# Moving Gelu, diagonals, roots, normalization and query splits between engines around an attention loop

### What does this kernel compute?

```python
x = x + tanh(g_xattn[0]) * align(ctx_1024, layernorm(x))             # dynamic time warping
x = x + tanh(g_ffn[0])   * memory(layernorm(x), w_q, keys, w_down, w_up)
x = x + tanh(g_xattn[1]) * attention(layernorm(x), ctx_1024, ctx_1024, Wq, bq, Wk, bk, Wv, bv, Wo, bo)
x = x + tanh(g_ffn[1])   * experts(layernorm(x), ...)                # 8 experts, top 2

# memory: 8 heads, one row of 8192 for each token and head
h = einsum('bnd,bnhkd->bnhk', x, w_down[indices])
h = gelu(h) * relu(scores)
return einsum('bnhk,bnhkd->bnd', h, w_up[indices])

# attention: 16 heads of 8, 1500 keys to a batch
attn = softmax(Q @ K.T / sqrt(8))
return (attn @ V) @ Wo + bo
```

### What does the change do?

- Gelu of tiles 2 and 3 stands ahead of the load of the exponential's table and ahead of the loop, instead of after chunk 4 with two table loads; their dot products are summed before the loop.
- The diagonals of tiles 0 and 1 are laid by one VectorE instruction each instead of eight of ScalarE.
- Tiles 0 and 1 take the deviation from ScalarE's square root (with loads of that table and of Gelu's again) and VectorE's reciprocal, instead of Newton steps on VectorE.
- Tiles 2 and 3 have their Newton steps and normalization on GpSimd; the query splits of tiles 1, 2 and 3 move from VectorE to GpSimd.
- `query_rows` of tile 1 move from before the loop to chunks 5 to 8 of batch 0; the memory output of tiles 2 and 3 moves from chunk 8 to chunk 2.
- `picks` is zeroed by GpSimd and filled by ScalarE instead of VectorE. The fills of ones in the key buffers change engines: buffer 0 from GpSimd to ScalarE, buffer 1 from ScalarE to GpSimd. Row scores use 96 rows, so that only the column scores wait for the ones.

```diff
-    DOT_AT, GATE_AT, TOK_AT = (3, 6), 10, 18
-    NORM_AT, SPLIT_AT = (0, 2), 20
-    TURN_C, QUERY_C, LAY_C = 5, 7, 5
-    GELU_C, MEMORY_C = 4, 8
+    N_ROOT = 12
+    GATE_AT, TOK_AT, STAT_AT = 1, 10, 12
+    MEMORY_C, TURN_C, QUERY_C, LAY_C = 2, 5, 7, 5
...
         def banks_of_rows(t, p):
-            return ps[6 + p % 2 if t < 2 else 7 - t % 2][0:NPR, :].rearrange("p (m n) -> p m n", m=2)
+            return ps[(6 + p % 2, 7, 7, 6)[t]][0:NPR, :].rearrange("p (m n) -> p m n", m=2)
...
             pool.wait_ge(s_ex, NB // 2)
-            nc.gpsimd.memset(ctxT[NPR:P, 0:KPW], 1.0 + 0x3F80 / 2.0 ** 23).then_inc(s_one[0], 1)
-            pool.wait_ge(s_one[0], 1)
+            nc.gpsimd.memset(picks, 0.0).then_inc(s_pz, 1)
+            pool.wait_ge(s_pz, 1)
...
+            def split_queries(i, t, nt):
+
+                q = Qm[:, 0:nt, :]
+                pool.wait_ge(s_qh, i + 1)
+                nc.gpsimd.tensor_tensor(q, q, QS[:, t:t + nt, 0, :], ALU.subtract).then_inc(s_rt, 1)
+                pool.wait_ge(s_rt, 1 if i == 1 else N_ROOT + 3)
+                nc.gpsimd.tensor_copy(QS[:, t:t + nt, 1, :], q).then_inc(s_rt, 1)
+                pool.wait_ge(s_rt, 2 if i == 1 else N_ROOT + 4)
+                nc.gpsimd.tensor_tensor(QS[:, t:t + nt, 2, :], q, QS[:, t:t + nt, 1, :], ALU.subtract).then_inc(s_qs, 1)
+
+            pool.wait_ge(s_gm, 2)
+            split_queries(1, 1, 1)
             for t in (2, 3):
                 pool.wait_ge(s_hs, t + 1)
                 if t == 2:
+                    pool.wait_ge(s_qs, 2)
                     pool.wait_ge(s_up, 2)
                 else:
-                    pool.wait_ge(s_dgp, 1)
+                    pool.wait_ge(s_gm, 3)
...
+            pool.wait_ge(s_gm, 4)
+            pool.wait_ge(s_ex, NB // 2)
+            nc.gpsimd.memset(ctxT[NPR:P, KPW:2 * KPW], 1.0 + 0x3F80 / 2.0 ** 23).then_inc(s_one[1], 1)
+            pool.wait_ge(s_one[1], 1)
+            pool.wait_ge(s_vr, 3)
+            half, y, a = (ln[:, 2:4, i] for i in (8, 9, 10))
...
+            for _ in range(3):
+                root(nc.gpsimd.tensor_tensor(a, y, y, ALU.mult))
+                root(nc.gpsimd.tensor_tensor(a, a, half, ALU.mult))
+                root(nc.gpsimd.tensor_scalar(a, a, 1.5, None, ALU.subtract))
+                root(nc.gpsimd.tensor_tensor(y, y, a, ALU.mult))
+            for t in (2, 3):
+                if t == 3:
+                    pool.wait_ge(s_x2, 3)
+                nc.gpsimd.tensor_scalar(x_tok[:, t, :], x1_tok[:, t, :], ln[:, t, 6:7], ln[:, t, 9:10], ALU.subtract,
+                                        ALU.mult).then_inc(s_x2, 1)
+            pool.wait_ge(s_x2, 4)
             pool.wait_ge(s_up, 4)
             nc.gpsimd.memset(kp_words[2][NPR:P, :], 1.0 + 0x3F80 / 2.0 ** 23).then_inc(s_one[2], 1)
...
             for b in range(NB - 1):
+                if b == 1:
+                    split_queries(2, 2, 2)
+                    pool.wait_ge(s_qs, 3)
...
-            nc.scalar.activation(ctxT[NPR:P, KPW:2 * KPW], two1[NPR:P, 0:1].broadcast_to([P - NPR, KPW]), ACT.Copy
-                                 ).then_inc(s_one[1], 1)
+            nc.scalar.activation(ctxT[NPR:P, 0:KPW], two1[NPR:P, 0:1].broadcast_to([P - NPR, KPW]), ACT.Copy
+                                 ).then_inc(s_one[0], 1)
+            act.wait_ge(s_pz, 1)
+            own = ident[:, :].rearrange("p (m r) -> p m r", r=G)
+            for c, (_, qx) in enumerate(PRODUCTS):
+                nc.scalar.activation(picks[:, :, qx, c::len(PRODUCTS)], own, ACT.Copy).then_inc(s_picks, 1)
...
-            for t in range(2):
-                gelu(t)
-                lay_gates(t)
-                lay_tokens(t, t, ps[7])
-                mask_queries(t, t, ps[6])
-                for p in range(NH // 4):
-                    query_rows(t, p)
+            gelu(0)
+            nc.scalar.activation(warm[:, 2:3], epsc[:, :], ACT.Sqrt)
+            token_deviation(0)
+            nc.scalar.activation(warm[:, 3:4], epsc[:, :], ACT.Gelu)
+            lay_tokens(0, 0, ps[7])
+            mask_queries(0, 0, ps[6])
+            gelu(1)
+            for p in range(NH // 4):
+                query_rows(0, p)
+            nc.scalar.activation(warm[:, 4:5], epsc[:, :], ACT.Sqrt)
+            token_deviation(1)
+            nc.scalar.activation(warm[:, 5:6], epsc[:, :], ACT.Gelu)
+            lay_tokens(1, 1, ps[7])
+            mask_queries(1, 1, ps[6])
...
-            nc.scalar.activation(warm[:, :], epsc[:, :], ACT.Exp)
             maxima_rows(0)
+            gelu(2)
+            gelu(3)
+            nc.scalar.activation(warm[:, 6:7], epsc[:, :], ACT.Exp)
...
-                    if b == 0 and c == GELU_C:
-                        gelu(2)
-                        gelu(3)
-                        nc.scalar.activation(warm[:, :], epsc[:, :], ACT.Exp)
...
+            def lay_gates(t):
+                ve.wait_ge(s_hs, t + 1)
+                nc.vector.tensor_tensor(
+                    diag[t], ident[0:TT, 0:TT].unsqueeze(1).broadcast_to([TT, NHK, TT]),
+                    hcol[:, t, :].unsqueeze(2).broadcast_to([TT, NHK, TT]), ALU.mult).then_inc(s_dg, 1)
...
             def normalize_tokens(t):
...
+                ve.wait_ge(s_sr, t + 1)
+                link(nc.vector.reciprocal(ln[:, t, 9:10], ln[:, t, 8:9]))
+                nc.vector.tensor_scalar(x_tok[:, t, :], x1_tok[:, t, :], ln[:, t, 6:7], ln[:, t, 9:10], ALU.subtract,
+                                        ALU.mult).then_inc(s_x2, 1)
...
             def attention_layer():
                 ve.wait_ge(s_xnc, 2)
                 down(0)
                 gates(0)
-                lay_picks()
+                lay_gates(0)
                 ve.wait_ge(s_x1c, 2)
                 add_memory(0)
+                token_moments(0).then_inc(s_vr, 1)
                 normalize_tokens(0)
-                split_queries(0, 0)
                 down(1)
+                split_queries()
+                gates(1)
+                ve.wait_ge(s_up, 1)
+                lay_gates(1)
...
                     reduce_pair(m)
-                    if m == 1:
-                        gates(1)
                     if m == 3:
                         add_memory(1)
+                        token_moments(1).then_inc(s_vr, 1)
+                    if m == 4:
                         normalize_tokens(1)
-                    if m == 5:
-                        split_queries(1, 1)
                 for step in range(7):
                     ve.wait_ge(s_dve, n)
                     split_maxima(0, step)
+                sum_dots(2)
+                sum_dots(3)
                 for k in range(UNITS, NB * UNITS):
                     b, u = k // UNITS, k % UNITS
-                    if b == 1 and u in DOT_AT:
-                        sum_dots(2 + DOT_AT.index(u))
...
+                    if b == 1 and u == STAT_AT:
+                        link(token_moments(2))
+                        link(token_moments(3))
+                        guess_roots()
...
-            pe.wait_ge(s_qs, 2)
-            for p in range(NH // 4):
-                query_rows(1, p)
-            pe.wait_ge(s_qpa, NH // 2)
+            pe.wait_ge(s_qh, 2)
+            pe.wait_ge(s_xl, 2)
             keep_busy(ps[7], 8)
             maxima_to_rows(0)
...
+                    if b == 0 and LAY_C <= c < LAY_C + NH // 4:
+                        pe.wait_ge(s_qs, 2)
+                        pe.wait_ge(s_vr, 3)
+                        query_rows(1, c - LAY_C)
```

More of the change, by code:

```diff
@@ L229, in build_gated_layers @@
         pad0 = sb("pad0", [P, 1])
-        warm = sb("warm", [P, 1])
+        warm = sb("warm", [P, 8])
         left_last = sb("left_last", [P, C], F16)
@@ L364, in build_gated_layers @@
         s_qpa = sem("query_parts_copied_by_act")
+        s_pz = sem("row_picks_zeroed")
         s_picks = sem("row_picks_ready")
@@ L380, in build_gated_layers @@
         s_x1c = sem("aligned_tokens_copied")
-        s_gm = sem("gathered_rows_weighed")
+        s_gm = sem("rows_weighed_and_gates_laid_by_pool")
         s_hs = sem("expert_gates_ready")
-        s_dg = sem("expert_gates_laid_by_act")
-        s_dgp = sem("expert_gates_laid_by_pool")
+        s_dg = sem("expert_gates_laid_by_dve")
         s_up = sem("memory_output_ready")
+        s_vr = sem("token_variances_ready")
+        s_sr = sem("token_deviations_ready")
+        s_rt = sem("inverse_roots_step")
         s_x2 = sem("tokens_normalized")
@@ L389, in build_gated_layers @@
         s_xl = sem("updated_tokens_copied")
-        s_bh = sem("query_biases_of_heads_ready")
         s_qm = sem("queries_of_a_head_masked")
@@ L586, in _, with root @@
                 if t == 2:
+                    pool.wait_ge(s_qs, 2)
                     pool.wait_ge(s_up, 2)
                 else:
-                    pool.wait_ge(s_dgp, 1)
+                    pool.wait_ge(s_gm, 3)
                 nc.gpsimd.tensor_tensor(
                     diag[t], ident[0:TT, 0:TT].unsqueeze(1).broadcast_to([TT, NHK, TT]),
```

(85 more changed lines are left out.)

### Where does the old version spend its time?

The page is one execution under the profiler, slowest core; times in us unless marked ns, Lnnn a source line. Parts: engine busy times, 40 slices in busy tenths (PEclk is TensorE's granted clock), DMA queues, the critical chain, the costliest instruction groups (busy, mean ns, idle before and its releaser), DMA issues.

```text
span 539.1 us, 10292 instructions
## 1 busy us (share of the span) xinstructions
PE 435.2 (81%) x4039; PEld 264.2 (49%) x4039; DVE 366.1 (68%) x1008; ACT 281.9 (52%) x491; POOL 86.0 (16%) x105
## 2 busy tenths in 40 slices
PE   3997888667888887257577568999989999989996
PEld 1343333335555574135445435666656566544443
DVE  7557999998666795868864757778869883371112
ACT  4365888755422591524245216466746567634443
POOL 2000000000000007777502602021010211100000
PEclk9999999998999999569797859799999999989999
DMA  8500565334522105486100780346273481000000
GB/s 287 213 2 0 154 195 163 118 101 122 170 68 64 52 3 117 113 203 150 34 1 1 162 183 2 72 103 149 53 146 85 90 283 34 2 0 0 1 0 18
DMA packets 28720, 50.07 MB, mean 93 GB/s; under 512 B 2464, under 2 KB 18400, under 8 KB 28672
## 3 DMA queue, kind: packets, MB, share of 16 engines
q1 hardware_dynamic: 26848, 45.74, 31.5%
q0 software_dynamic: 1536, 3.67, 2.7%
q10 hardware_dynamic: 288, 0.00, 0.0%
HBM read 39.96 MB, written 9.45 MB: 92 GB/s over the span
## 4 chain that ended last, share of the span: by engine, by line
PE 51%; DVE 30%; issue 6%; DMA 4%; POOL 4%; ACT 4%; SPq 1%; DVEq 0%; POOLq 0%
PE banks L1720 8%; PE banks L1696 8%; PE banks L1768 6%; PE banks L1832 5%; DVE arena L1320 5%; DVE work L1349 4%; PE banks L1846 4%; DVE mx L1103 3%; DVE arena L1373 2%; DMA arena<-key_parts 2%; PE banks L1408 2%; PE banks L1546 2%; PE banks L1662 2%; DVE work L1315 2%; PE banks L1412 2%
## 5 line engine op out<-in xcount | busy, mean ns | idle before, releaser
L1103 DVE TENSOR_REDUCE mx<-banks 112x1 f32<-112x500 f32 x168 | 107.9, 676 | 35.1 <-PE banks L1696 34.5
L851 ACT ACTIVATE arena<-banks 128x896 f32<-128x896 f32 x96 | 87.9, 916 | 69.1 <-PE banks L1768 68.0
L1696 PE MATMUL banks<-ctxT,arena 128*112 128x500 bf16 x144 | 56.4, 412 | 9.5 <-DVE mx L1103 6.6
L1720 PE MATMUL banks<-arena 128*32 128x112 f32 (+1 forms) x1536 | 60.6, 275 | 4.2 <-issue 3.3
L1430 PE MATMUL banks<-steps,one 128*128 128x500 f16 (+1 forms) x149 | 42.3, 357 | 11.1 <-DVE hcol L1049 10.5
L1720 PEld LDWEIGHTS banks<-arena 128*32 128x32 f32 (+1 forms) x1536 | 35.4, 112 | 25.6 <-issue 22.9
L1768 PEld LDWEIGHTS banks<-arena,ctxT 128*128 128x128 bf16 (+1 forms) x576 | 40.5, 110 | 12.0 <-issue 5.5
L1768 PE MATMUL banks<-arena,ctxT 128*128 128x112 bf16 (+1 forms) x576 | 44.6, 223 | 0.0
L1349 DVE SCALAR_TENSOR_TENSOR work<-twice,banks,arena 128x202 f32<-128x202 f32 x68 | 29.5, 434 | 18.8 <-PE banks L1546 18.8
L1320 DVE TENSOR_TENSOR_SCAN arena<-work,arena 128x100 f32<-128x100 f32 x70 | 29.8, 426 | 7.4 <-ACT work L663 5.0
L1469 PE MATMUL banks<-arena,minusb 128*128 128x375 bf16 x64 | 20.0, 331 | 17.8 <-ACT arena L672 15.0
(11 more groups left out here) (288 smaller groups left out, 760.5 us busy)
## 6 DMA issues: line engine op xcount, KB each, us to landing
ctxT<-key_parts SPq DMA_DIRECT2D x36, 375.0 KB, 6.3
key_parts<-arena SPq DMA_DIRECT2D x32, 281.2 KB, 2.8
ctxT<-in_ctx_T SPq DMA_DIRECT2D x12, 500.0 KB, 9.0
arena<-key_parts SPq DMA_DIRECT2D x12, 375.0 KB, 7.5
ctxT<-in_ctx_nat SPq DMA_DIRECT2D x5, 750.0 KB
arena<-in_ctx_nat SPq DMA_DIRECT2D x3, 750.0 KB
arena<-in_L_ffn_W SPq DMA_DIRECT2D x1, 2048.0 KB, 9.1
arena<-in_fold_w SPq DMA_DIRECT2D x1, 768.0 KB, 5.7
```

Of the source, the lines that this page charges most:

```text
L851: nc.scalar.activation(Pt[0:rows, g % 2, :].rearrange("p (a n) -> p a n", a=2), banks[0:rows, 2 + 2 * (g % 2):4 + 2 * (g % 2), 0:HQ // 2], ...
L1103: nc.vector.tensor_reduce(mx3[:, b % 2, u // NPIECE, u % NPIECE:u % NPIECE + 1], ps[k % 2][0:2 * NJ, 0:PIECE], AX_X, ALU.max).then_inc(s_m ...
L1696: nc.tensor.matmul(ps[k % ring][0:2 * NJ, 0:PIECE], QP[:, u // NPIECE, b, :], KP[b % 3][:, u // NPIECE, (u % NPIECE) * PIECE:(u % NPIECE + ...
L1720: last = nc.tensor.matmul(ps[6 + b % 2][q:q + 32, o:o + 2 * NJ], vals[0:rows, v0:v0 + 32], Pt[0:rows, g % 2, 2 * t * NJ:2 * (t + 1) * NJ], ...
```

### What were the times without the change?

| what | value |
|---|---|
| median of 3 runs | 536.01 us (534.08 to 536.66) |
| profiled execution | 540.89 us, span 539.1 us |
| PE (TensorE) busy | 435.2 us, 81% |
| PEld (weight load) busy | 264.2 us, 49% |
| DVE (VectorE) busy | 366.1 us, 68% |
| ACT (ScalarE) busy | 281.9 us, 52% |
| POOL (GpSimd) busy | 86.0 us, 16% |
| granted TensorE clock, mean | 0.936 of full speed |

### Faster or slower?

Run time went down by 4.5%.

The kernel after took 513.83 us (median of 4 runs, 510.19 to 518.46) where the kernel before, measured beside it, took 536.34 us (534.08 to 539.32). The ratio is 0.9554, with a 95% interval of 0.9476 to 0.9632; it is of the fast runs, without the one of 518.46 us, which lies 1.6% above the fastest.

The account below looks back on a forecast made before the run. The prediction took waiting between engines, none of them full, as the bound. Its terms, 9 us ahead of the loop and 3, 4 and 4 in it, sum to 20 us saved, giving 516 us, range 507 to 527.

Parts of the forecast that it names:

- the main mechanism: Serial stretch from gathered rows to row maxima and first two attention batches: no engine is full, each waits for the next.
- the four terms of the sum: Ahead of the loop 9 us; in the loop net 3, key load wait 4, normalization and split off VectorE 4; sum 20.
- The gain inside batch 0: In the loop: the 2.77 us Gelu table wait and most slow stretch go, less stalls and 2.8 us query rows; net 3.
- The end of the wait for the third key load: Memory output at chunk 2 instead of 8 starts the load early enough to end a 5.18 us wait; 4 us count.
- Taking normalization and split of tiles 2 and 3 off VectorE in batch 1: In the loop: the split caused the last 2.75 us wait; 4 us with the slow clock after it.
- The stretch ahead of the loop: Gathered rows to first exponential: 10 us of savings stand against GpSimd's products gating the Gelu; 9 us kept.
- Gathers 2 us earlier: Ahead of the loop: the long fill of ones leaves GpSimd, so gathers start about 2 us earlier, an estimate.
- About 1 us from the root on ScalarE: Ahead of the loop: ScalarE's root instead of a chain of small VectorE steps gives about 1 us.
- About 2 us from tile 1's dot products in VectorE's wait for tile 0's queries: Ahead of the loop: the second tile's dot products move into VectorE's wait for tile 0's queries, about 2 us.
- 5 us from taking tile 1's split and query rows off the path: Ahead of the loop: split of 2.40 us and query rows of 4.08 us leave, row-score reductions partly fill in; 5 us.
- 1 us lost because GpSimd's products gate the third and fourth Gelu: Ahead of the loop: GpSimd's 4.84 us of products gate these Gelus and so the first exponential; 10 us becomes 9.
- The danger named for the other side: GpSimd's longer queue holds TensorE at chunk 2 and the turn of the last tokens: about 541 us; slower given 0.04.

### Why was the prediction right, and where its sum was not?

The prediction was 516 us, 507 to 527; the kernel after took 513.83 us against 536.34 us. The direction and the main mechanism were right. Three of the four terms of the sum were mis-sized, one too high (9 us counted, 6.2 measured) and two too low (3 counted, 7.2 measured; 4 counted, 6.4 measured), so that the errors partly cancelled: that the time came within 3 us is in part luck.

**The main cause** is the early Gelu and memory output of tiles 2 and 3. Put alone into the kernel before, it made it 14.2 us faster by the ratio (525.75 us beside 539.03 us, ratio 0.9737, interval 0.9704 to 0.977), of about 24 us for the whole change at that base (0.0446 of 539.03). With both taken out of the kernel after, the kernel took 10.8 us more by the ratios (525.11 us, ratio 0.9754). It works in two ways. The dot products, the Gelu and its two table loads no longer break into batch 0, and the load of the third buffer of key parts, which shares memory with the gathered rows, starts early enough to land before batch 1 wants it: with the memory output alone put back to chunk 8, TensorE waited 7.07 us for that load at the turn of the batch, which took 9.0 us instead of 4.5. That kernel took 521.60 us, by the ratios 4.6 us more than the kernel after; this total is within the noise of the two intervals and holds another delay of 3.4 us in the profile (the overlap below), so the turn is the evidence and not the total.

**The gain inside batch 0 was counted as 3 us; it measured 7.2** (first to last exponential, 29.4 to 22.2 us). The prediction counted the table gap of 2.77 us and the slow stretch behind it, and subtracted 2.8 us of query rows of tile 1 and new stalls. Two costs of the old order were left out, both in the trace of before: with the dot products between VectorE's reductions the first three chunks took 6.8 us (starts of their exponentials, 274.68 to 281.52) where three later ones take 4.4, and behind the memory output TensorE waited 1.64 us for a reduction that stood behind VectorE's additions. The query rows were counted too high: with them and their split put back ahead of the loop, chunks 5 to 9 took 1.7 us less, not 2.8, and batch 0 as a whole 22.1 us.

**The end of the wait for the third key load was counted as 4 us; the turn to batch 1 became 5.2 us shorter** (9.76 to 4.54 us). That step was right.

**Taking normalization and split of tiles 2 and 3 off VectorE in batch 1 was counted as 4 us, the slow clock after it included; that stretch became 6.4 us shorter** (28.9 to 22.5 us, from the first row score of batch 1 to the transposes of the next maxima). TensorE's idle time in it fell by 2.7 us (28.94 less 24.81 busy, to 22.51 less 21.12); the other 3.7 us are its busy time for the same 299 matmuls, at a granted clock of 0.89 instead of 0.74. With the Newton steps, normalization and split put back on VectorE, TensorE idled for 4.9 us in this stretch, with gaps of 1.28 and 2.75 us: the gaps come from VectorE's work. The clock does not follow from it: the same gap of 2.75 us at the split was followed by matmuls of 0.64 us in the kernel before, and by one of 0.39 us at a granted clock of 1.00 with the work put back, where the stretch took 24.4 us with TensorE busy for 19.5 us. That kernel took 3.7 us more than the kernel after by the ratios (520.92 us, ratio 0.9622), but this is no confirmation of the 4 us, as its profile lost 3.4 us ahead of the loop, through the overlap below. What decides whether the level falls after a gap of this length is open.

**The stretch ahead of the loop was counted as 9 us; it measured 6.2** (69.6 to 63.4 us from GpSimd's first fill behind the sums of the alignment, here called the fill, to the first exponential). Its steps:

- Gathers 2 us earlier: right. The first one left 13.4 us behind the fill before, 11.0 us after. Half of it is the instruction that writes the indices, 1.38 us before and 0.17 us after; before, it ended at 217.08, with a fill of GpSimd's that ended at 217.06:

```profile
210.99 6.07 POOL L557 MEMSET arena<- 32x7168 bf16 x1
```

- About 1 us from the root on ScalarE: right. From the addition of tile 0's memory output to the written tile it took 3.1 us before, 1.8 us after.
- About 2 us from tile 1's dot products in VectorE's wait for tile 0's queries: wrong. Tile 1's rows had not landed, and the split of tile 0 had to stand behind the dot products. VectorE's timeline of the kernel after:

```profile
244.00 1.23 DVE L1085 TENSOR_TENSOR work<-arena,x_tok 112x1024 f32<-112x1024 f32 x1 [1.55 <-DMA arena<-in_w_tab,idx]
245.26 1.22 DVE L1087 TENSOR_REDUCE hcol<-work 112x8 f32<-112x1024 f32 x1
246.40 0.38 DVE L1129 TENSOR_TENSOR work<-work 128x224 f32<-128x224 f32 x1
...
250.64 1.72 DVE L1159 TENSOR_REDUCE mx<-banks 112x3 f32<-112x1500 f32 x1 [1.85 <-PE banks L1740]
```

  The split begins at 246.40, behind the dot products, although ScalarE had its input ready at 245.31. Before, the same dot products ended at 247.75, just as TensorE delivered the first row scores, so they had cost nothing. At the first reduction only 0.9 us of the 5 us counted so far were left (42.7 us behind the fill before, 41.8 us after).
- 5 us from taking tile 1's split and query rows off the path: right. From the first reduction to the first exponential it took 26.9 us before and 21.6 us after, and with both put back ahead of the loop the kernel took 5.1 us more by the ratios (520.15 us, ratio 0.9649). The 2.40 us that the prediction took for the split are only the first of its three instructions, and about 2 us of them are not its own length: it stood beside GpSimd's two products (259.69 to 264.53) and ended 0.25 us behind them, at 264.78, where the same instruction for tile 0 took 0.39 us. What left the path here is in good part that overlap.
- 1 us lost because GpSimd's products gate the third and fourth Gelu: wrong in kind. They ended at 266.8, and VectorE came to the sums only at 268.1. The first exponential did wait, from 270.9, when TensorE had its scores, to 272.2, but behind the sums, two Gelus and the exponential's table (1.28 us).

The danger named for the other side, GpSimd's longer queue, showed itself at one place only, and not as a queue. In the profile with the memory output back at chunk 8, GpSimd's product (from 261.38) overlapped VectorE's normalization of tile 1 (from 261.08); that instruction took 2.75 us instead of 0.35, and the first exponential came 66.8 us behind the fill instead of 63.4. With GpSimd made to wait for that instruction, in one run, it took 0.34 us and the exponential came at 63.5 us. The Trainium skill, "SBUF — State Buffer", section "SBUF: two separate sides", says that VectorE, in instructions of a two-port mode or (against a GpSimd instruction that reads SBUF) with two SBUF inputs, and GpSimd share a pair of ports, which the first to start holds for its whole instruction while the other is blocked; the trace agrees on the length (GpSimd's two products take 4.84 us together, so one about 2.4 us, which is what the VectorE instruction lost), while the profile shows VectorE's start 0.30 us ahead of GpSimd's.

### What carries over to other kernels?

Price a short dependent task inside a pipelined loop by what stands behind it (here a table switch, and a load that could not start before the memory was free), not by its own length: moved ahead of the loop and put early, it gave 14.2 us by the ratio. Work moved into a gap gains nothing if its input is late or if something was already hiding it. When an engine is given work beside VectorE, look for VectorE instructions that grew from a fraction of a microsecond to the length of the neighbour's, in the kernel before as well: a price read from such an instruction is the price of the overlap and not of the work.

### What did the runs show of the hardware?

- A switch of ScalarE's table took 1.28 us, and the next activation followed within 0.02 us (279.34 plus 1.28, then 280.63, in the run with the Gelu in the loop). The Trainium skill, "ScalarE: Activation LUTs", section "What ACT_TABLE_LOAD costs", gives about 1283 ns for the load, which agrees, and about 1380 ns more for a drain; none of that shows here, and the measurement decides.
- The granted clock after a TensorE gap of 2.75 us differed from run to run at the corresponding place: matmuls of 0.64 us behind it in the kernel before and in the run with the early Gelu alone, one of 0.39 us in the run with tiles 2 and 3 back on VectorE.
